# An attention and FFN kernel on one core: context loads ahead of late matrices, ternary sums ahead of int8 scales, and VectorE work given to ScalarE and GpSimd

## The chip, the cores and the metric

The kernel runs on one core of one Trainium2 chip. The metric is the device time of one execution in microseconds (us). The core has TensorE (PE; its weight loads are listed apart as PEld), VectorE (DVE), ScalarE (ACT), GpSimd (POOL) and SyncE (SP), which here only issues DMAs. The engines run side by side and order themselves by semaphores: an instruction can raise one when it is done, and an engine can wait until one has reached a value. Each engine works off its own list strictly in order, so what stands behind a waiting instruction waits too.

## The reference

Sixteen sequences of 128 tokens with 256 features (x) and as many context tokens (ctx) go through four steps, each added to x:

```python
x = x + _L0_xattn_ref(16, 128, 256, L0_xattn_w, L0_xattn_u, _layernorm(x, axis=-1), ctx_2048)   # WKV: a scan over tokens
x = x + _L0_ffn_ref(_layernorm(x, axis=-1), L0_ffn_w1, L0_ffn_b1, L0_ffn_w2, L0_ffn_b2)          # int8 FFN with GELU
x = x + _L1_xattn_ref(_layernorm(x, axis=-1), ctx_2048, L1_xattn_QW, L1_xattn_Qb, L1_xattn_KW, L1_xattn_Kb, L1_xattn_VW, L1_xattn_Vb)
x = x + _L1_ffn_ref(_layernorm(x, axis=-1), L1_ffn_w_up, L1_ffn_w_down)                          # Hadamard, ternary weights
```

The WKV step carries a numerator and a denominator over the 128 tokens of a sequence; its keys are the normalised x, its values the context. The int8 FFN quantises its whole input with one scale (the largest absolute value over 127), the weights w1 (1024 x 256) and w2 (256 x 1024) with one scale a row, and quantises the GELU's output again with one scale for the whole tensor: no second product can begin before the last GELU value is known. The second attention is softmax attention over the feature axis. The last FFN applies a Hadamard transform, quantises each token to 8 bits, multiplies with weights rounded to -1, 0 or 1 with one scale a matrix (its mean absolute value), squares the positive part, and does the same with the second matrix.

## The kernel before

The kernel has three stages. Each engine's list is written out by two planners: `stage_a` and `stage_c` take pairs of a lag and a function, and at every step call each function, in the order given, for the pair of sequences that is its lag behind. So the order in the call is the order on the engine.

**Stage A** (the WKV step) goes through eight pairs. For pair p TensorE transposes the context (`a_values`, L1081) and the normalised x (`a_keys`, L1072) into PSUM; ScalarE takes the exponential (L549); VectorE multiplies it with the values (L788) and scans numerator (L799) and denominator (L794); TensorE then brings the denominators and numerators of the pair before back (`a_back`, L1100 and L1101) and projects the context with the second attention's K and V weights (`a_project`, L1088 and L1090); ScalarE takes logarithm and exponential for the reciprocal (L561, L566) and copies the projections out (L555, L556). VectorE multiplies (`a_parts`, L805) and mixes (L812), GpSimd adds to x (L421), VectorE takes layer statistics (L821, L720), GpSimd turns them into a reciprocal root, scale and shift (L390, L392, L430, L432), ScalarE normalises (L573), and VectorE takes the largest absolute value (L832). Two pairs use PSUM in turn: before pair p, `a_values` and `a_keys` wait for `parts_ready` of pair p - 2, raised by L805. In between lie other jobs: VectorE's statistics of x in four groups (`x_group`, L710; the last group, sequences 8 to 15, in step 2), the scales of w1 and w2, and the rounding and transposing of w1. The last pair's normalisation is done on VectorE (L829), released by GpSimd's L392.

The context has four buffers, of which pair p uses two. A buffer's next load waits until the context in it has been both transposed (`vT_ready`) and projected (`kv_ready`). The SP queue issues, in this order: x of sequences 0 and 1, context 0 and 1, x 2 and 3, context 2 and 3, x 4 to 7, w1, x 8 to 11, x 12 to 15, w2, the two ternary matrices, and then in a loop context 4 to 15, each behind its two waits.

**The FFN stage** ("b") begins with the scale of the whole input: VectorE's maximum (L843), a transpose on TensorE, VectorE's L845 to L847, a broadcast on TensorE, and L849, with some matmuls on unused data in between (`keep_clock`). VectorE quantises z in quarters (`b_round`, L858; ScalarE does the third, L601); TensorE transposes each (`b_turn`), and VectorE copies the transposes out of PSUM to bf16 (`b_turned`, L863): two copies for the first half of the tokens (r = 0), two for the second. For each half, eight chunks of 128 hidden units follow: TensorE multiplies (L1176), ScalarE applies GELU (L611), VectorE takes the largest absolute value (L894, the tile `h_max`). Chunk k = 8 r + c. PSUM banks 0 to 3 hold two chunks in turn, banks 4 to 7 the transposes. Between the chunks TensorE turns the second half of z (after chunk 1), multiplies with ones to spread w2's scales and the ternary sums over all partitions (`b_spread`, after chunk `B_SPREAD`), and transposes w2 (`b_w2`, after chunks 6 to 9); VectorE computes the ternary scales (`b_ternary`) behind h_max of chunk `B_SPREAD`. Before the GELUs, ScalarE sums the absolute ternary weights (L595), rounds w2 (L598) and loads the GELU table; GpSimd adds b2 to x (L438), then rounds the first ternary matrix.

**Stage C** does the rest in a pipeline of pairs, from the second FFN scale (L843 to L849 again) on: ScalarE rounds the hidden values (L628), VectorE finishes them (L922), and so on. VectorE rounds the second ternary matrix in its first step (L903, L909) while GpSimd adds the FFN's output to x (L467). The change touches nothing in this stage.

Of the kernel before, what the change touches and what calls it, by code (L numbers as in the profile page):

```python
# [40 lines left out]
ALU = mybir.AluOpType  # L41
# [16 lines left out]

X_LOADS = (0, 2), (2, 4), (4, 8), (8, 12), (12, 16)
X_GROUPS = (0, 2), (2, 4), (4, 8), (8, 16)  # L60
B_SPREAD, B_W2 = 4, range(6, 10)
DVE_FLIES = PAIRS - 2, PAIRS - 1
LAST = PAIRS - 1

# [13 lines left out]
def build(nc, x, ctx, vectors, w_flat, consts, qkv_t, w1, w2, b2, up_t, down_t, out):  # L78
    es = ExitStack()
    with es:  # L80
# [253 lines left out]
        @block.sync  # L334
        def _(sp):
            def load_x(i):
                first, end = X_LOADS[i]
                sp.dma_start(x_all[:, first * DIM:end * DIM].rearrange("p (n d) -> p n d", d=DIM),  # L338
                             x[first:end].rearrange("n p d -> p n d")).then_inc(x_in[i], 16)

            def load_ctx(s):
                sp.dma_start(ctx_t[s], ctx[s]).then_inc(ctx_in[s], 16)

            load_x(0)
            load_ctx(0)
            load_ctx(1)
            load_x(1)
            load_ctx(2)
            load_ctx(3)
            load_x(2)  # L350
            sp.dma_start(raw_w1.rearrange("p (c i) -> p c i", i=DIM), w1.rearrange("(c p) i -> p c i", p=P)).then_inc(w1_in, 16)
            for i in range(3, len(X_LOADS)):
                load_x(i)
            sp.dma_start(raw_w2.rearrange("p (c i) -> p c i", i=HID1), w2.rearrange("(c p) i -> p c i", p=P)).then_inc(w2_in, 16)
            for i, (t, o) in enumerate(((up_t, HID2), (down_t, DIM))):
                sp.dma_start(raw_tern[:, i * HID1:(i + 1) * HID1].rearrange("p (c o) -> p c o", o=o), t.rearrange("(c p) o -> p c o", p=P)).then_inc(tern_in, 16)
            with sp.Fori(0, ROUNDS - 1) as r:
                for s, n in seqs(r):
                    sp.wait_ge(kv_ready, n + 1)
                    sp.wait_ge(vT_ready, n + 1)  # L360
                    sp.dma_start(ctx_t[s], ctx[ds(n + STREAMS, 1)].rearrange("n p d -> p (n d)")).then_inc(ctx_in[s], 16)


            def v_load(g):
                for s, n in pair_seqs(g):
                    sp.wait_ge(attn_ready, n + 1)
                    sp.dma_start(v_t[s], seq(v_all, n)).then_inc(v_in[s], 16)

            def store(g):
                for s, n in pair_seqs(g):  # L370
                    sp.wait_ge(y_ready, n + 1 + PAIR)
                    sp.dma_start(out[ds(n, 1)].rearrange("n p d -> p (n d)"), seq(x_all, n)).then_inc(stored, 16)

            sp.wait_ge(kv_copied, PAIRS)
            sp.wait_ge(kv_ready, SEQS)
            stage_c(sp, (0, v_load), (3, store))
            sp.wait_ge(stored, 16 * SEQS)

        @block.gpsimd
        def _(pool):  # L380
# [59 lines left out]
            x_group(0)  # L440
            x_group(1)
            stage_a(pool, (1, a_begin), (2, a_x2), (2, a_x2_rstd), (at_step(1), lambda: x_group(2)), (at_step(2), lambda: x_group(3)))
            pool.wait_ge(b2_in, 16)
            pool.wait_ge(qz_ready, 3)
            pool.wait_ge(qz_act, 1)
# [78 lines left out]
        def _(act):  # L524
# [64 lines left out]
            stage_a(act, (0, a_key), (1, w1_turn), (1, a_project), (0, a_exp), (1, a_log), (1, a_recip), (0, w1_round), (2, a_norm))  # L589


            act.wait_ge(s2_ready, 1)
            act.wait_ge(tern_in, 32)
            for i in range(2):
                nc.scalar.activation(tern_abs_out[:, i * HID1:(i + 1) * HID1], raw_tern[:, i * HID1:(i + 1) * HID1], ACT.Abs,  # L595
                                     accum_out=tern_sum[:, i:i + 1]).then_inc(tern_abs, 1)
            for c in range(KC):
                nc.scalar.activation(w2_rows[c][:, :], raw_w2[:, c * HID1:(c + 1) * HID1], ACT.Identity, bias=round_bias[:, :], scale=s12i[:, OC1 + c:OC1 + c + 1]).then_inc(w2_rounded, 1)  # L598
            nc.scalar.preload_act_table(ACT.Gelu)
# [4 lines left out]
            for r in range(2):  # L604
                for c in range(OC1):
                    act.wait_ge(up1_ready, r * OC1 + c + 1)
                    parts_of_chunk = 2 if r and c == OC1 - 1 else 1
                    n = HALF // parts_of_chunk
                    for i in range(parts_of_chunk):
                        src, dst = c % 2 * 2 * BANK + i * n, r * HALF + c * 2 * HALF + i * n  # L610
                        nc.scalar.activation(hid[:, dst:dst + n], psum[:, src:src + n], ACT.Gelu,  # L611
                                             bias=b1_col[:, c:c + 1], scale=s1x[:, c:c + 1]).then_inc(gelu_ready, 1)


            for u in range(4):
# [78 lines left out]
        def _(dve):  # L694
# [81 lines left out]
                link(nc.vector.tensor_scalar(s12[:, part], s12[:, part], 1.0 / QMAX, INT8_EPS, ALU.mult, ALU.max))  # L776
                nc.vector.reciprocal(s12i[:, part], s12[:, part]).then_inc(s2_ready, 1)

            def w2_diagonal():
                for c in range(KC):  # L780
                    last = nc.vector.tensor_scalar(diag_s2[:, c * P:(c + 1) * P], ident, s12[:, OC1 + c:OC1 + c + 1], None, ALU.mult)
                last.then_inc(diag_s2_ready, 1)

            def a_entries(h, p):

                dve.wait_ge(e_ready, p + 1)
# [80 lines left out]
            def b_ternary():  # L867

                dve.wait_ge(s2_spread, 1)
                link(nc.vector.tensor_scalar(tern[:, :], bank(7, 2, DIM), 1.0 / (HID2 * DIM), SCALE_MIN, ALU.mult, ALU.max))  # L870
                link(nc.vector.reciprocal(tern_i[:, :], tern[:, :]))
                link(nc.vector.scalar_tensor_tensor(gain2[:, :], tern[:, 0:1], FWHT2 * LIMIT ** 2, tern[:, 0:1], ALU.mult, ALU.mult))
                nc.vector.tensor_scalar(gain2_lim[:, :], gain2[:, :], 1.0 / LIMIT, None, ALU.mult).then_inc(gain2_ready, 1)
                link(nc.vector.tensor_tensor(gain2_out[:, :], gain2[:, :], tern[:, 1:2], ALU.mult))
                nc.vector.tensor_copy(s2_all[:, :], bank(7, DIM)).then_inc(s2_copied, 1)

            b_round(0, 0)
            b_round(0, 1)
# [1 line left out]
            b_turned(0, 1)  # L880
            nc.vector.tensor_scalar(s1x[:, :], s12[:, 0:OC1], scale_col[:, 0:1], None, ALU.mult).then_inc(s1x_ready, 1)
            b_round(1, 1)
            w2_diagonal()
            b_turned(1, 0)
            b_turned(1, 1)
            for r in range(2):
                for c in range(OC1):
                    k = r * OC1 + c
# [172 lines left out]
        def _(pe):  # L1061
# [86 lines left out]
            pe.wait_ge(mix_ready, PAIRS)  # L1148
            keep_clock(16, 1, w1T[:, 0, 0:P], w1T[:, 0, 0:BANK])
            spread_max(0, max1, max1_row, scale1, scale1_all)  # L1150
            keep_clock(4, 1, w1T[:, 0, 0:P], w1T[:, 0, 0:BANK])


            def b_free(r, half):
# [25 lines left out]
            def b_spread():  # L1180

                pe.wait_ge(tern_abs, 2)
                pe.wait_ge(diag_s2_ready, 1)
                b_free(1, 1)
                mm(bank(7, DIM), ones[:, :], diag_s2[:, :], start=True, stop=True)
                mm(bank(7, 2, DIM), ones[:, :], tern_sum[:, :], start=True, stop=True).then_inc(s2_spread, 1)

            def b_w2(u):
                pe.wait_ge(w2_rounded, KC)
                if u == 3:  # L1190
                    pe.wait_ge(s2_copied, 1)
                for o in range(2):
                    for c in range(KC):
                        at = (2 * u + o) * P
                        last = tr(bank16(4 + u, P, o * DIM + c * P), low(w2_rows[c][:, at:at + P]), ident16[:, :])
# [181 lines left out]
```

## Time and profile before

| what | us |
|---|---|
| median of three runs (lowest, highest) | 259.43 (257.58, 260.83) |
| the profiled execution | 259.62 |
| its span, first to last instruction | 257.5 |
| TensorE busy in the span | 213.5 (83%) |
| VectorE busy | 201.4 (78%) |
| ScalarE busy | 178.1 (69%) |
| GpSimd busy | 135.8 (53%) |

All rows are of the profiled execution and count from the span's start. Of its 259.62 us, 2.12 lie around the span. An engine's busy share is an average over the three stages. The granted clock is the share of TensorE's full 2.4 GHz; 0.50 is 1.2 GHz. A row of the timeline gives start, duration and instruction; an "x8" in it is several of one line merged, and its duration is from the first start to the last end. In square brackets stands how long the engine sat idle before it and what ended that.

### The profile page before, as it was taken

To read this page: it belongs to the slowest core of one execution; us is meant where nothing else is said; L and a number is where in the kernel's file an instruction comes from. 1 tells how busy PE (TensorE), PEld (TensorE's weight loads), DVE (VectorE), ACT (ScalarE), POOL (GpSimd) and SP (SyncE) were. 2 spreads that over 40 slices of the span, in tenths; PEclk is the share of its full clock that TensorE was granted. 3 is DMA by queue.
4 is the path that set the end of the run, shared out by engine and by line. 5 is a ranking of instruction groups with operands and counts; after the bars stand their busy time and mean duration, and the time that the engine had idled before them with its cause. 6 is when DMAs were issued, how large, how long until landed. Compare 5 with 4: busy or idle time off the path is not lost.

```text
span 257.5 us, 4465 instructions
## 1 busy us (share of the span) xinstructions
PE 213.5 (83%) x1474; PEld 165.4 (64%) x1474; DVE 201.4 (78%) x466; ACT 178.1 (69%) x357; POOL 135.8 (53%) x244
## 2 busy tenths in 40 slices
PE   8893969879795799977678799899999999796774
PEld 8681949768574344324356678797978788685542
DVE  4685697968799689998776766969697988688873
ACT  2464467667765689997446878899998695957602
POOL 3342363543533149980323679696969697931100
PEclk9798698979999999999999999999999999999988
DMA  5996010101000000001001000111110202010111
GB/s 167 300 374 222 1 41 25 40 20 42 3 0 0 0 4 0 0 3 41 0 0 41 23 22 0 45 42 43 41 41 5 79 4 82 0 43 0 43 41 41
DMA packets 11897, 12.34 MB, mean 48 GB/s; under 512 B 1122, under 2 KB 11364, under 8 KB 11876
## 3 DMA queue, kind: packets, MB, share of 16 engines
q1 hardware_dynamic: 11152, 11.54, 13.5%
q10 hardware_dynamic: 724, 0.53, 0.8%
q8 instruction: 12, 0.20, 0.3%
q14 instruction: 9, 0.07, 0.1%
HBM read 7.87 MB, written 2.10 MB: 39 GB/s over the span
## 4 chain that ended last, share of the span: by engine, by line
DVE 35%; POOL 20%; PE 16%; ACT 13%; SPq 5%; issue 5%; DMA 4%; DVEq 0%; POOLq 0%
DVE h_max L894 7%; DMA ctx_all<-in_ctx 4%; SPq L338 3%; POOL x_all L467 3%; POOL z_all L518 3%; POOL z_all L508 3%; POOL z_all L517 3%; POOL z_all L509 3%; DVE entries L922 3%; PE psum L1301 2%; PE psum L1222 2%; ACT z_all L573 2%; DVE a L1022 2%; POOL x_veps L390 2%; DVE z_all L1006 2%
## 5 line engine op out<-in xcount | busy, mean ns | idle before, releaser
L1100 PE MATMUL psum<-diag_bonus,entries 128*128 128x128 f32 x128 | 27.3, 318 | 5.0 <-ACT v_all L556 3.9
L1100 PEld LDWEIGHTS psum<-diag_bonus,entries 128*128 128x128 f32 x128 | 23.4, 228 | 6.8 <-ACT v_all L556 5.3
L1125 PE MATMUL psum<-w1T 128*128 128x512 bf16 x76 | 19.5, 399 | 2.3 <-DVE parts L812 2.2
L390 POOL TENSOR_TENSOR x_veps<-x_mv,ln_eps 128x2 f32<-128x2 f32 x16 | 8.2, 515 | 23.7 <-DVE x_mv L720 23.1
L611 ACT ACTIVATE hid<-psum,vecs,s1x 128x1024 f32<-128x1024 f32 (+1 forms) x17 | 18.8, 1152 | 1.4 <-PE psum L1176 1.2
L1101 PE MATMUL psum<-cst,states 128*128 128x128 f32 x64 | 19.7, 308 | 0.0
L467 POOL TENSOR_TENSOR x_all<-parts,x_all 128x256 f32<-128x256 f32 x16 | 11.9, 763 | 14.0 <-DVE parts L928 13.7
L639 ACT ACTIVATE psum<-psum,neg_max 128x256 f32<-128x256 f32 x32 | 14.3, 446 | 6.5 <-DVE neg_max L945 6.4
L628 ACT ACTIVATE hid<-hid,round_bias,scale_col 128x1024 f32<-128x1024 f32 x15 | 17.6, 1235 | 1.7 <-DVE scale_col L849 1.7
L1301 PE MATMUL psum<-cst,z_all 128*128 128x128 f32 x128 | 16.2, 280 | 3.0 <-DVE x_all L1052 3.0
L894 DVE TENSOR_REDUCE h_max<-hid 128x1 f32<-128x1024 f32 (+1 forms) x17 | 18.2, 1146 | 0.0
L1176 PE MATMUL psum<-states,w1T 128*128 128x512 bf16 x64 | 16.3, 381 | 1.5 <-ACT hid L611 1.2
L1301 PEld LDWEIGHTS psum<-cst,z_all 128*128 128x128 f32 x128 | 15.2, 195 | 3.5 <-DVE z_all L1017 3.5
L1235 PE MATMUL psum<-kT_all,log_den 128*128 128x256 f32 x64 | 15.7, 388 | 1.2 <-DVE x_all L964 0.9
L1222 PE MATMUL psum<-w2T,entries 128*128 128x256 bf16 x128 | 15.3, 273 | 0.8 <-DVE entries L922 0.8
L1251 PE MATMUL psum<-states,ctx_all 128*128 128x256 f32 x64 | 15.3, 382 | 0.5 <-ACT states L646 0.5
L680 ACT ACTIVATE z_all<-psum,round_bias,f 128x512 f32<-128x512 f32 x15 | 10.9, 786 | 6.2 <-DVE f L1031 6.2
L438 POOL TENSOR_TENSOR x_all<-x_all,b_all 128x256 f32<-128x256 f32 x16 | 11.1, 745 | 7.1 <-DVE parts L858 7.1
L1222 PEld LDWEIGHTS psum<-w2T,entries 128*128 128x128 bf16 x128 | 12.4, 98 | 3.6 <-DVE entries L922 1.3
L561 ACT ACTIVATE log_den<-psum 128x512 f32<-128x512 f32 x8 | 4.8, 597 | 13.7 <-PE psum L1101 13.7
L1235 PEld LDWEIGHTS psum<-kT_all,log_den 128*128 128x128 f32 x64 | 11.5, 190 | 3.8 <-ACT log_den L633 1.8
L1125 PEld LDWEIGHTS psum<-w1T 128*128 128x128 bf16 x76 | 7.3, 102 | 10.2 <-issue 3.6
(193 smaller groups left out, 652.8 us busy)
## 6 DMA issues: line engine op xcount, KB each, us to landing
ctx_all<-in_ctx SPq DMA_DIRECT2D x16, 128.0 KB, 2.4
hid<-in_L_ffn_w SPq DMA_DIRECT2D x2, 1024.0 KB, 10.7
ctx_all<-v_all SPq DMA_DIRECT2D x16, 128.0 KB, 2.0
out<-x_all SPq DMA_DIRECT2D x16, 128.0 KB, 1.7
x_all<-in_x SPq DMA_DIRECT2D x3, 512.0 KB, 11.5
x_all<-in_x SPq DMA_DIRECT2D x2, 256.0 KB, 4.7
raw_tern<-in_up_t SPq DMA_DIRECT2D x1, 512.0 KB, 8.3
raw_tern<-in_down_t SPq DMA_DIRECT2D x1, 512.0 KB, 10.2
```

Source lines behind the costliest of these rows:

```text
L467: nc.gpsimd.tensor_tensor(seq(x_all, n), ffn1[s], seq(x_all, n), ALU.add).then_inc(x3_ready, 1)
L611: nc.scalar.activation(hid[:, dst:dst + n], psum[:, src:src + n], ACT.Gelu, bias=b1_col[:, c:c + 1], scale=s1x[:, c:c + 1]).then_inc(gelu_ ...
L628: nc.scalar.activation(h, h, ACT.Identity, bias=round_bias[:, :], scale=scale_col[:, 3:4]).then_inc(h_rounded, 1)
L894: nc.vector.tensor_reduce(h_max[:, k + i:k + i + 1], hid[:, at:at + n], AX.X, ALU.max, apply_absolute_value=True).then_inc(h_maxed, 1)
L1100: mm(out, entry[:, 1:SPAN], diag_bonus[:, c, :], start=True, stop=False)
L1101: last = mm(out, state[:, 0:TOK], ident, start=False, stop=True, is_transpose=True)
L1125: mm(bank(b, rhs.shape[-1]), lhsT, rhs, start=True, stop=True)
L1176: last = mm(bank(c % 2 * 2 + t), w1T[:, i, c * P:(c + 1) * P], qzT[r][:, i, t * BANK:(t + 1) * BANK], start=(i == 0), stop=(i == KC - 1))
L1222: last = mm(bank(s, DIM), qh[s][:, o * P:(o + 1) * P], w2T[:, o, :], start=(o == 0), stop=(o == OC1 - 1))
L1235: last = mm(attn_bank(s, DIM, c * DIM), qT[s][:, c * P:(c + 1) * P], seq(kT_all, n), start=True, stop=True)
L1251: last = mm(attn_bank(s, DIM), v_t[s][:, k * P:(k + 1) * P], probT[s][:, k * DIM:(k + 1) * DIM], start=(k == 0), stop=(k == KC - 1))
L1301: last = mm(down_bank(s, P, j * P), fly2[s][:, j * P:(j + 1) * P], had, start=True, stop=True)
```

## The change

On the SP queue, context 4 and 5 are issued before x load 3 (sequences 8 to 11), context 6 and 7 before x load 4 (12 to 15), and w2 and the ternary matrices after that; the loop begins a round later. Each context load keeps its two waits. ScalarE sums the ternary weights before it waits for w2's scales. GpSimd, not VectorE, multiplies the identity with w2's scales, as one product of 128x256 behind its last reciprocal root of stage A. The copies of the second half's transposes (r = 1) go from VectorE to ScalarE, behind the GELUs of chunks 2 and 3. `B_SPREAD` becomes 3, its products go to bank 4 in place of 7, and the first w2 transpose waits until they are copied. Two of the clock-keeping matmuls ahead of the first transposes go.

```diff
-B_SPREAD, B_W2 = 4, range(6, 10)
+B_SPREAD, B_W2 = 3, range(6, 10)
...
-            for i in range(3, len(X_LOADS)):
-                load_x(i)
+            def next_ctx(s, n):
+                sp.wait_ge(kv_ready, n + 1)
+                sp.wait_ge(vT_ready, n + 1)
+                sp.dma_start(ctx_t[s], ctx[ds(n + STREAMS, 1)].rearrange("n p d -> p (n d)")).then_inc(ctx_in[s], 16)
+            for h in range(2):
+                for s, n in half_seqs(h, h):
+                    next_ctx(s, n)
+                load_x(3 + h)
...
-            with sp.Fori(0, ROUNDS - 1) as r:
+            with sp.Fori(1, ROUNDS - 1) as r:
                 for s, n in seqs(r):
-                    sp.wait_ge(kv_ready, n + 1)
-                    sp.wait_ge(vT_ready, n + 1)
-                    sp.dma_start(ctx_t[s], ctx[ds(n + STREAMS, 1)].rearrange("n p d -> p (n d)")).then_inc(ctx_in[s], 16)
+                    next_ctx(s, n)
...
             stage_a(pool, (1, a_begin), (2, a_x2), (2, a_x2_rstd), (at_step(1), lambda: x_group(2)), (at_step(2), lambda: x_group(3)))
+            pool.wait_ge(s2_ready, 1)
+            nc.gpsimd.tensor_tensor(diag_s2[:, :].rearrange("p (c o) -> p c o", c=KC), ident.unsqueeze(1).to_broadcast([P, KC, P]),
+                                    s12[:, OC1:OC1 + KC].unsqueeze(2).to_broadcast([P, KC, P]), ALU.mult).then_inc(diag_s2_ready, 1)
...
-            act.wait_ge(s2_ready, 1)
             act.wait_ge(tern_in, 32)
...
+            act.wait_ge(s2_ready, 1)
             for c in range(KC):
...
+                    if r == 0 and c in (2, 3):
+                        half = c - 2
+                        act.wait_ge(qz_turned, 2 + half + 1)
+                        nc.scalar.activation(qzT[1][:, :, half * BANK:(half + 1) * BANK],
+                                             bank16(4 + 2 * half, KC * 2 * BANK, 0, KC).rearrange("p (c t) -> p c t", c=KC)[:, :, 0:BANK],
+                                             ACT.Identity, bias=unround_bias[:, :], scale=LOW_SCALE).then_inc(qzT_ready, 1)
...
-            w2_diagonal()
-            b_turned(1, 0)
-            b_turned(1, 1)
...
-            keep_clock(4, 1, w1T[:, 0, 0:P], w1T[:, 0, 0:BANK])
+            keep_clock(2, 1, w1T[:, 0, 0:P], w1T[:, 0, 0:BANK])
...
-                b_free(1, 1)
-                mm(bank(7, DIM), ones[:, :], diag_s2[:, :], start=True, stop=True)
-                mm(bank(7, 2, DIM), ones[:, :], tern_sum[:, :], start=True, stop=True).then_inc(s2_spread, 1)
+                b_free(1, 0)
+                mm(bank(4, DIM), ones[:, :], diag_s2[:, :], start=True, stop=True)
+                mm(bank(4, 2, DIM), ones[:, :], tern_sum[:, :], start=True, stop=True).then_inc(s2_spread, 1)
...
-                if u == 3:
+                if u == 0:
                     pe.wait_ge(s2_copied, 1)
+                if u == 2:
+                    b_free(1, 1)
```

## Rows read from the trace of the kernel before

**Rows 1.** The chain that ended last, in order of time: start, us, what.

```profile
14.88 9.43 DMA ctx_all<-in_ctx
...
103.91 12.46 DVE h_max L894 x12
```

**Rows 2.** Timeline of the SP queue: context loads 4 to 11.

```profile
14.88 29.39 SPq L361 DMA_DIRECT2D ctx_all<-in_ctx  x8
```

**Rows 3.** Timeline of stage A, pairs 1 to 3, on all engines.

```profile
19.18 0.61 PE L1090 MATMUL psum<-qkvT,ctx_all 128*128 128x128 f32 x4
...
19.99 1.18 DVE L805 TENSOR_TENSOR parts<-psum,recip 128x1024 f32<-128x1024 f32 x1
...
22.52 0.58 ACT L556 ACTIVATE v_all<-psum 128x512 f32<-128x512 f32 x1
...
23.34 1.26 POOL L421 TENSOR_TENSOR x_all<-x_all,parts 128x512 f32<-128x512 f32 x1
...
24.45 1.08 PE L1081 MATMUL psum<-cst,ctx_all 128*128 128x128 f32 x4 [3.33 <-DMA ctx_all<-in_ctx]
...
26.00 1.11 PE L1072 MATMUL psum<-cst,kn_all 128*128 128x128 f32 x4
...
27.78 0.69 DVE L788 TENSOR_TENSOR entries<-entries,psum 128x512 f32<-128x512 f32 x1 [4.74 <-ACT entries L549]
28.38 0.75 DVE L821 BATCH_NORM_STATS2 x_stats<-x_all 128x6 f32<-128x256 f32 x2
...
30.55 2.69 DVE L710 BATCH_NORM_STATS2 x_stats<-x_all 128x6 f32<-128x256 f32 x8
...
35.99 0.66 PE L1072 MATMUL psum<-cst,kn_all 128*128 128x128 f32 x4
...
38.60 0.75 DVE L821 BATCH_NORM_STATS2 x_stats<-x_all 128x6 f32<-128x256 f32 x2 [0.53 <-POOL x_all L421]
...
42.11 1.23 DVE L805 TENSOR_TENSOR parts<-psum,recip 128x1024 f32<-128x1024 f32 x1 [1.25 <-PE psum L1101]
```

**Rows 4.** The page's 40 slices: what the DMA moved in each.

```profile
GB/s 167 300 374 222 1 41 25 40 20 42 3 0 0 0 4 0 0 3 41 0 0 41 23 22 0 45 42 43 41 41 5 79 4 82 0 43 0 43 41 41
```

**Rows 5.** Windows: PE, PEld, DVE, ACT, POOL busy; granted clock, DMA share, GB/s.

```profile
24.40:27.00 2.60, 2.55 (x11) 1.84 (x12) 0.00 (x0) 0.00 (x0) 0.20 (x1) 0.50 0.03 9
```

**Rows 6.** DMA issues of x, sequences 4 to 15: KB each, median us to landing.

```profile
x_all<-in_x SPq DMA_DIRECT2D x3, 512.0 KB, 11.5
```

**Rows 7.** Timeline from the end of stage A through the FFN stage.

```profile
86.59 0.73 DVE L829 TENSOR_SCALAR z_all<-x_all,x_mv,x_rstd 128x256 f32<-128x256 f32 x2 [0.83 <-POOL x_rstd L392]
...
93.53 2.30 ACT L611 ACTIVATE hid<-psum,vecs,s1x 128x1024 f32<-128x1024 f32 x2 [0.73 <-PE psum L1176]
...
94.75 1.29 DVE L863 TENSOR_SCALAR states<-psum 128x1024 bf16<-128x1024 f16 x2 [0.82 <-PE psum L1168]
...
95.96 5.71 DVE L894 TENSOR_REDUCE h_max<-hid 128x1 f32<-128x1024 f32 x5
96.06 3.54 ACT L611 ACTIVATE hid<-psum,vecs,s1x 128x1024 f32<-128x1024 f32 x3 [0.24 <-PE psum L1176]
...
99.83 13.13 ACT L611 ACTIVATE hid<-psum,vecs,s1x 128x1024 f32<-128x1024 f32 x12 [0.23 <-PE psum L1176]
...
118.22 5.78 ACT L628 ACTIVATE hid<-hid,round_bias,scale_col 128x1024 f32<-128x1024 f32 x5 [1.65 <-DVE scale_col L849]
```

**Rows 8.** Groups by line and shape, 80 to 118 us: busy us, mean ns.

```profile
L438 POOL TENSOR_TENSOR x_all<-x_all,b_all 128x256 f32<-128x256 f32 x16 | 11.1, 745 | 7.1 <-DVE parts L858 7.1
...
L617 ACT ACTIVATE w2T<-psum,unround_bias 128x512 bf16<-128x512 f16 x4 | 2.4, 698 | 0.0
```

**Rows 9.** Timeline of the first step of stage C, VectorE and GpSimd.

```profile
120.70 0.75 DVE L903 TENSOR_SCALAR raw_tern<-raw_tern,tern_i 128x1024 f32<-128x1024 f32 x1
...
121.99 1.87 POOL L467 TENSOR_TENSOR x_all<-parts,x_all 128x256 f32<-128x256 f32 x2 [6.75 <-DVE parts L928]
122.28 0.99 DVE L909 TENSOR_SCALAR raw_tern<-raw_tern 128x1024 f32<-128x1024 f32 x1
```

More of the change, by code:

```diff
@@ L777, in w2_scales @@
                 nc.vector.reciprocal(s12i[:, part], s12[:, part]).then_inc(s2_ready, 1)
[L779 to L782, printed above, removed]
             def a_entries(h, p):
@@ L869, in b_ternary @@
                 dve.wait_ge(s2_spread, 1)
-                link(nc.vector.tensor_scalar(tern[:, :], bank(7, 2, DIM), 1.0 / (HID2 * DIM), SCALE_MIN, ALU.mult, ALU.max))
+                link(nc.vector.tensor_scalar(tern[:, :], bank(4, 2, DIM), 1.0 / (HID2 * DIM), SCALE_MIN, ALU.mult, ALU.max))
                 link(nc.vector.reciprocal(tern_i[:, :], tern[:, :]))
@@ L874, in b_ternary @@
                 link(nc.vector.tensor_tensor(gain2_out[:, :], gain2[:, :], tern[:, 1:2], ALU.mult))
-                nc.vector.tensor_copy(s2_all[:, :], bank(7, DIM)).then_inc(s2_copied, 1)
+                nc.vector.tensor_copy(s2_all[:, :], bank(4, DIM)).then_inc(s2_copied, 1)
             b_round(0, 0)
```

## The prediction

> **What bounds the kernel now.** I read the chain of work that ended last first, because the engines' shares of busy time average over three stages (WKV attention, int8 FFN, the pipelined rest). Its longest single piece is no computation: 9.43 us, from 14.88, in which the chain is a DMA that brings context into its buffer [rows 1]. The queue's timeline tells why it is late: SP issues it only after the last x loads, w2 and the two ternary matrices, at 14.88 [rows 2], and it lands behind all of them; the DMA moves 374 GB/s in the slice from 12.9 to 19.3 us [rows 4]. The engines' timeline shows the price: TensorE begins to transpose pair 2's context (L1081) at 24.45 after 3.33 us of idleness ended by this DMA, and VectorE sits 4.74 us until L788 at 27.78 [rows 3]. From there VectorE is almost continuously busy to 33.9 and the chain goes VectorE, GpSimd, ScalarE, VectorE, once a pair, to the end of the stage.
>
> In the FFN stage the chain is VectorE's h_max: twelve of them from 103.91 to 116.37 [rows 1]. GELU on ScalarE ends at 112.96 (99.83 + 13.13) [rows 7], so VectorE runs 3.4 us behind it.
>
> **Stage A: context ahead of late matrices.** ctx 4 and 5 now go out as soon as pair 0's projections are done, well before pair 1's (19.79), and have only the first x loads, w1 and ScalarE's small loads ahead, 3.15 MB by their sizes. The page's slices of 6.44 us move 167 and 300 GB/s, 3.0 MB by 12.9, then 374 [rows 4]: they are through by about 13.3, and the context lands near 15. So the DMA is no longer what ends last at L1081. Next comes the bank: pair 2's banks are pair 0's, free when L805 ends at 21.17 (19.99 + 1.18) [rows 3]. From L1081's start to L1072's end TensorE took 2.66 us in that step (24.45 to 27.11), at a granted clock of 0.50, the 1.2 GHz level [rows 3, 5]; one pair later its L1072 part took 0.66 in place of 1.11 [rows 3], so the whole takes 2.66 x 0.66 / 1.11 = 1.58 at full clock. TensorE will have paused only from 21.1 on, not 3.3 us, so I take the faster: 21.25 + 1.58 = 22.8. ScalarE is free of L556 at 23.10 (22.52 + 0.58), so its exponential ends near 23.7 and L788 starts at 23.75, not 27.78: 4.03 us earlier. Then L821 must wait for GpSimd's L421, which ends at 24.60 (23.34 + 1.26): it starts at 24.65 in place of 28.38, 3.73 earlier. What follows on VectorE (den scan, the eight L710, parts) is in order and moves by 3.73. One step on I expect a loss. TensorE, early and at the faster clock, ends pair 2's projections some 3 us (an estimate) before VectorE frees pair 1's banks near 31.3, and idles about as long as the 3.33 after which the rows show 0.50; at that level pair 3's keys come 1.1 us later (2.66 against 1.58). ScalarE and L788 then start about 0.95 late, of which 0.53 is taken up by the wait for GpSimd that VectorE has behind it (38.60) [rows 3]: 0.4 stays. So stage A moves by 3.73 at full clock and 3.3 at half; I take **-3.5**, ends -4.03 and -3.2.
>
> What this moves: x load 3 goes out after ctx 5, load 4 after ctx 7, which waits for pair 1's projections (L1090 ends at 19.79, [rows 3]). Load 4 is thus issued near 20.6, far later than before. It is needed when L710 reaches sequence 12: the eight start at 30.55 - 3.73 = 26.8, four of them take 1.35, so at 28.15. With ctx 7 it is 0.65 MB, 1.7 us at 374 GB/s [rows 4], and lands near 24 to 25. If it shared the DMA evenly with w2 and the ternary matrices behind it, 2.75 MB would take 7.3 us: 28. So nothing here, at most 0.6. w2 and the ternary matrices land by 30 and are read only at the end of the stage. The loop's context loads follow them, and the first is needed a step after pair 3's, near 40.
>
> **FFN stage.** (a) The ternary sums run on ScalarE before s2 is ready. ScalarE's path there ends in GELU 0, which at 93.53 waits for TensorE [rows 7]: 0. Two fewer clock-keeping matmuls free TensorE earlier for transposes that wait for VectorE's quantised z anyway: 0; should the clock fall to 0.50 there, about what it costs pair 2's keys, +1.1.
>
> (b) The diagonal on GpSimd. VectorE loses two small multiplies, which stood before h_max 0. But GpSimd's next instruction after its last rsqrt is now this 128x256 product, and the same rsqrt releases VectorE's L829 at 86.59 [rows 7], which stands on the chain. The rows show such a meeting: L903 took 0.75 alone, L909, of the same shape, took 0.99 beside two GpSimd additions of 128x256, which took 1.87 together [rows 9] against 0.745 each elsewhere [rows 8]. So the two engines hold each other up. Bounds 0 (VectorE is first) and +0.74 (a whole GpSimd product); both start together here, with some 0.25 of start-up hidden, so I take **+0.5**. The Trainium skill's "SBUF — State Buffer", section "Who interferes with whom", says that the shared pair of ports is an exclusive lock held for an instruction, and that whoever issues second blocks. By that rule the term would be 0 or about 0.74, and the time 256.2 or 256.9; rows 9 agree in kind, since both engines lost time there.
>
> (c) qzT's second half. VectorE loses two copies of 0.65 (1.29 together, plus 0.82 of waiting for TensorE [rows 7]); with the diagonal gone it is free for h_max 0 as soon as GELU 0 ends: 94.73 in place of 95.96, 1.23 earlier. ScalarE gets them between GELU 2, 3 and 4. No such copy of 1024 from PSUM to bf16 stands in the trace: its like with 512 takes 0.698 [rows 8], so between 0.70 and 1.40; nearest by shape is GELU itself, 1024 from PSUM, at a pitch of 1.16 (2.30 for two, 3.54 for three) [rows 7]. I take 1.16. In the old frame: GELU 2 ends at 97.22 (as before, 96.06 start), copy to 98.4, GELU 3 to 99.55, copy to 100.7, GELU 4 to 101.87. h_max 0, 1, 2 (1.14 each: 5.71 for five [rows 7]) run 94.73 to 97.01 and 97.27 to 98.41; h_max 3 must wait for GELU 3: 99.60 to 100.74. The ternary scales, now behind h_max 3, take 2.2 (from 101.67, where five h_max end, to 103.91 [rows 1]), to 102.95; then one chunk more than the twelve pieces of before, 1.14 + 12.5 = 13.65: **116.6 against 116.37, +0.25**. The head start of 1.23 is lost in front of h_max 3, since ScalarE does slowly what VectorE did fast. With 0.70 a copy the end is 116.15 (-0.2), with 1.40 116.85 (+0.5). The first w2 transpose now waits for the scales (102.95); GELU 5 to 7 are fed in time, within 0.2. ScalarE's last GELU ends near 115.0, and its w2T copies and table load end 2.0 later than before, near 118.6: it waited 1.65 for the FFN scale [rows 7], now for nothing, and is some 0.2 behind the scale; VectorE, which needs ScalarE's first rounded chunk only after its own first, covers that: 0.
>
> **Sum.** -3.5 + 0.5 + 0.25 = -2.75, against the profiled execution of 259.62 (span 257.5 and 2.12 around it, which stay): 256.9. The median of the three runs is 0.19 lower, 259.43: 256.7.
>
> **Rivals.**
> 1. The FFN stage keeps its head start (copies cheap or placed in idle time, no meeting on L829). For: VectorE is the bound there and loses the diagonal and 1.29 us of copies. Against: ScalarE has hardly any gaps between GELUs, 0.23 at 99.83. Then -4.0 - 1.2 = -5.2: 254.2.
> 2. Slower: x load 4 lands late. One place, L710 at sequence 12, in order on VectorE, so all of stage A waits. The three loads of 512 KB took 11.5 us from issue to landing (median) [rows 6]; from 20.6 that is 32.1, 3.95 after need: -2.75 + 3.95 = +1.2, 260.6. It decides from a landing after 30.9 on. Against: those 11.5 us lay behind 2 to 3 MB, this load behind 0.13. The Trainium skill's "DMA: Bandwidth & Descriptors", section "Queues, rings and completion order", says that on each engine descriptors are consumed in ring order, so what is issued behind load 4 would not delay it; no row here shows the order of two loads.
> 3. The clock eats the gain: TensorE, idle longer in steps 3 and 4, stays at 0.50 in stretches that the trace does not show. One such stretch costs VectorE 1.25 us of waiting for num at L805 (42.11) [rows 3]; two more, 2.5: -2.75 + 2.5, 259.2, nothing to be measured. Against: a wait at L805 counts only where VectorE, not ScalarE, ends last in the step. That the change does nothing, because another load ends last, would give the same.
>
> **How the numbers follow.** The forecast gets 0.68, rival 1 0.14, rival 2 0.06, rival 3 0.12. The forecast's own bounds: low -4.03 + 0 - 0.2 = -4.2, 255.2; high -3.2 + 0.74 + 0.5 + 0.6 = -1.4, 258.0. With the 1.1 of a fallen clock it would end at 259.1. The range, 254.0 to 259.0, reaches down to rival 1 and up to there, and leaves out rivals 2 and 3. A measurement of this kernel can tell about 2%, 5.2 us, from no change. Under 254.2: half of rival 1 and a tail of the forecast with copies in gaps, 0.14. Over 264.6: rival 2 would need 4 us more, 0.02. Within: 0.84.
>
> **What would show it.** Right: L1081's third group starts near 21.3 with no DMA as its releaser; L788's wait of 4.74 is under 1; the first FFN max (L843 of z_max) 3 to 3.5 earlier; a wait of about 1 us in front of h_max 3 for GELU; L829 longer than 0.73 for two; from there to the end the same length. Wrong: L710 waiting on a DMA (rival 2); den and num at 0.50 with VectorE waiting over 2 us at L805 (rival 3); h_max ended a microsecond sooner after the FFN's first max than before (rival 1). The forecast fails if stage A gains under 2 us or the FFN stage changes by more than 1.2 either way.

## The result and the profile after

The changed kernel takes 258.35 us (median of 20 runs, 256.12 to 260.72), the kernel before, in 20 runs beside it, 260.78 (257.58 to 263.15). The ratio is 0.9925, 95% interval 0.9899 to 0.9951: a gain of 1.95 us (0.0075 x 260.78), between 1.3 and 2.6. The medians, 2.43 apart, are of all runs, the ratio of the fast ones alone. The forecast was 2.75. That looks like a small miss, but it is the sum of two larger ones of opposite sign, which the stages show.

The profiled execution after took 257.43 us, span 255.6. Its timeline of the SP queue and of the engines in stage A, the lines that answer to [rows 2] and [rows 3] (start, us, instruction, in brackets the idle time before it and what ended it; line numbers have moved: L805 is now L816, L788 L799, L821 L832, L1081 L1089, L710 L726, L894 L902, L829 L840 and L872 L883):

```profile
13.30 2.05 SPq L357 DMA_DIRECT2D ctx_all<-in_ctx  x2
...
21.63 0.43 SPq L338 DMA_DIRECT2D x_all<-in_x  x1
...
21.84 1.18 DVE L816 TENSOR_TENSOR parts<-psum,recip 128x1024 f32<-128x1024 f32 x1
...
23.08 0.66 PE L1089 MATMUL psum<-cst,ctx_all 128*128 128x128 f32 x4
...
25.48 0.69 DVE L799 TENSOR_TENSOR entries<-entries,psum 128x512 f32<-128x512 f32 x1 [0.58 <-ACT entries L559]
26.50 0.75 DVE L832 BATCH_NORM_STATS2 x_stats<-x_all 128x6 f32<-128x256 f32 x2 [0.34 <-POOL x_all L428]
28.68 2.68 DVE L726 BATCH_NORM_STATS2 x_stats<-x_all 128x6 f32<-128x256 f32 x8
...
33.20 1.12 PE L1089 MATMUL psum<-cst,ctx_all 128*128 128x128 f32 x4 [3.04 <-DVE parts L816]
...
36.56 0.69 DVE L799 TENSOR_TENSOR entries<-entries,psum 128x512 f32<-128x512 f32 x1 [0.97 <-ACT entries L559]
37.17 0.75 DVE L832 BATCH_NORM_STATS2 x_stats<-x_all 128x6 f32<-128x256 f32 x2
```

The DMA no longer releases pair 2's transposes: they start at 23.08, 0.06 us after L816 has freed pair 0's banks at 23.02 (21.84 + 1.18). VectorE's wait at pair 2 has gone from 4.74 to 0.58. The eight L726 wait for no DMA, though x load 4 went out only at 21.63. But the banks came free 1.85 us later than the 21.17 of before, and so VectorE's L832 is 1.88 earlier than before (26.50 against 28.38), not 3.73. One step on it is 1.43 earlier (37.17 against 38.60): 0.45 is lost there, where TensorE, after 3.04 us of idleness, begins pair 3's transposes at the lower clock. The windows of that stretch (PE, PEld, DVE, ACT, POOL busy; granted clock, DMA share, GB/s):

```profile
33.20:36.00 2.80, 2.80 (x12) 1.97 (x13) 2.39 (x3) 0.46 (x2) 2.64 (x5) 0.50 0.00 0
```

Why were the banks late? The opening was: TensorE and VectorE need the identity matrix, and the timeline of VectorE's opening shows its arrival. First before, then after:

```profile
5.12 0.41 DVE L739 TENSOR_TENSOR steps<-steps_i,cst 2x256 bf16<-2x256 int32 x1 [0.53 <-DMA cst<-in_constants]
```

```profile
6.09 0.46 DVE L755 TENSOR_TENSOR steps<-steps_i,cst 2x256 bf16<-2x256 int32 x1 [1.50 <-DMA cst<-in_constants]
```

The loads ahead of it are issued alike in both kernels, yet it is in a microsecond later (0.97). The other 0.88 of the 1.85 is lost on the way from there to the banks, in which pair 1's transposes (L1089) took 1.06 us at the lower clock, before 0.69 (L1081). Whether the late identity is the change or chance is the question of the experiments.

The FFN stage after, in the timeline, beside [rows 7]:

```profile
85.06 0.61 POOL L451 TENSOR_TENSOR diag_s<-cst,s 128x256 f32<-128x256 f32 x1
...
85.12 1.02 DVE L840 TENSOR_SCALAR z_all<-x_all,x_mv,x_rstd 128x256 f32<-128x256 f32 x2 [0.83 <-POOL x_rstd L399]
...
86.90 0.17 DVE L854 TENSOR_REDUCE maxes<-z_max 128x1 f32<-128x16 f32 x1
...
93.57 2.35 DVE L902 TENSOR_REDUCE h_max<-hid 128x1 f32<-128x1024 f32 x2 [1.23 <-ACT hid L621]
...
95.98 1.10 ACT L626 ACTIVATE states<-psum,unround_bias 128x1024 bf16<-128x1024 f16 x1
96.11 1.22 DVE L902 TENSOR_REDUCE h_max<-hid 128x1 f32<-128x1024 f32 x1 [0.19 <-ACT hid L621]
...
98.21 1.22 DVE L902 TENSOR_REDUCE h_max<-hid 128x1 f32<-128x1024 f32 x1 [0.88 <-ACT hid L621]
...
99.73 0.35 DVE L883 SCALAR_TENSOR_TENSOR gain<-tern 128x1 f32<-128x1 f32 x1
...
101.14 13.66 DVE L902 TENSOR_REDUCE h_max<-hid 128x1 f32<-128x1024 f32 x13
114.84 0.17 DVE L854 TENSOR_REDUCE maxes<-h_max 128x1 f32<-128x17 f32 x1
```

The same two maxima in the timeline before:

```profile
88.09 0.17 DVE L843 TENSOR_REDUCE maxes<-z_max 128x1 f32<-128x16 f32 x1
...
116.39 0.17 DVE L843 TENSOR_REDUCE maxes<-h_max 128x1 f32<-128x17 f32 x1
```

GpSimd's diagonal and VectorE's normalisation run at the same time, and VectorE's pair takes 1.02 in place of 0.73. h_max 0 starts 6.67 us after the first FFN max (86.90) in place of 7.87, so the head start is there, and it is lost as forecast: VectorE waits 0.19 us for GELU 2 and 0.88 for GELU 3, which stands behind ScalarE's first copy. From the first FFN max to the second (114.84) it is 27.94 us, before 28.30.

### The profile page after: what moved, and what is told of

It reads as the page before. It is cut to its first block, busy times and chain, and to the rows that moved or that the text cites. A ratio compares the mean times of both kernels' runs of the same rounds, so it can differ in the third digit from the quotient of the medians.

```text
span 255.6 us, 4440 instructions
## 1 busy us (share of the span) xinstructions
PE 210.1 (82%) x1465; PEld 163.1 (64%) x1472; DVE 200.3 (78%) x462; ACT 179.8 (70%) x359; POOL 135.8 (53%) x245
## 3 DMA queue, kind: packets, MB, share of 16 engines
HBM read 7.87 MB, written 2.10 MB: 39 GB/s over the span
## 4 chain that ended last, share of the span: by engine, by line
DVE 27%; POOL 17%; PE 12%; ACT 6%; issue 3%; DVEq 0%
DVE h_max L902 6%; POOL x_all L477 3%; POOL z_all L528 3%; POOL z_all L518 3%; POOL z_all L527 3%; POOL z_all L519 3%; DVE entries L930 3%; PE psum L1311 2%; DVE a L1030 2%; DVE z_all L1014 2%; DVE kn_all L741 2%; PE psum L1245 2%; PE psum L1232 1%; POOL kn_all L489 1%; DVE x_stats L941 1%
## 5 line engine op out<-in xcount | busy, mean ns | idle before, releaser
L1108 PE MATMUL psum<-diag_bonus,entries 128*128 128x128 f32 x128 | 25.8, 306 | 4.7 <-ACT v_all L566 4.0
L1108 PEld LDWEIGHTS psum<-diag_bonus,entries 128*128 128x128 f32 x128 | 22.2, 217 | 6.4 <-ACT v_all L566 6.3
L902 DVE TENSOR_REDUCE h_max<-hid 128x1 f32<-128x1024 f32 (+1 forms) x17 | 18.4, 1153 | 2.3 <-ACT hid L621 2.3
L1109 PE MATMUL psum<-cst,states 128*128 128x128 f32 x64 | 19.1, 299 | 0.0
L1133 PE MATMUL psum<-w1T 128*128 128x512 bf16 x69 | 16.7, 379 | 2.5 <-DVE parts L823 2.2
L1261 PEld LDWEIGHTS psum<-states,ctx_all 128*128 128x128 f32 x64 | 11.5, 190 | 2.2 <-issue 0.9
L1014 DVE TENSOR_TENSOR z_all<-psum,z_all 128x512 f32<-128x512 f32 x16 | 10.5, 689 | 3.1 <-ACT z_all L690 3.1
```

The source lines that it names most:

```text
L902: nc.vector.tensor_reduce(h_max[:, k + i:k + i + 1], hid[:, at:at + n], AX.X, ALU.max, apply_absolute_value=True).then_inc(h_maxed, 1)
L1108: mm(out, entry[:, 1:SPAN], diag_bonus[:, c, :], start=True, stop=False)
L1109: last = mm(out, state[:, 0:TOK], ident, start=False, stop=True, is_transpose=True)
L1133: mm(bank(b, rhs.shape[-1]), lhsT, rhs, start=True, stop=True)
L1261: last = mm(attn_bank(s, DIM), v_t[s][:, k * P:(k + 1) * P], probT[s][:, k * DIM:(k + 1) * DIM], start=(k == 0), stop=(k == KC - 1))
```

## The experiments

I had two theories on stage A. A, cover: before, pair 2 waited for a load that lands by the DMA queue alone, so whatever the opening lost was hidden under that wait; with the wait gone the opening goes straight through to the end. B: the new order itself slows the opening. And one on the FFN stage: ScalarE gives back what VectorE gains.

**The same kernels again.** `before_again`, the kernel before; no edit.

> The kernel before, once more, to see how much its opening varies. Theory A (cover): the time at which VectorE's first L805 ends (21.17 in the first trace) varies by 1 us or more from run to run, yet L788 of pair 2 still starts near 27.8, since the context load that it waits for lands by the DMA queue alone. Theory B (the reorder itself slows the opening): L805 ends near 21.2 again, identity in by 5.1.

`after_again`, the changed kernel; no edit.

> The changed kernel, once more. Theory A: the first parts product ends anywhere between 21 and 23.1, and pair 2's L799 starts 2.3 to 2.6 behind it, so its start varies with the opening. Theory B: it ends near 23.0 again, with the identity matrix in at 6.1.

**One half of the change each.** `queue_only` is the kernel before with the new SP order, `ffn_only` the changed kernel with the old one:

```diff
 # queue_only
-            for i in range(3, len(X_LOADS)):
-                load_x(i)
...
+            for h in range(2):
+                for s, n in half_seqs(h, h):
+                    next_ctx(s, n)
+                load_x(3 + h)
...
 # ffn_only: the reverse of it, on the changed kernel
```

> Only the SP queue's new order. Theory A: ratio 0.988 to 0.994, stage A 1.4 to 3.4 us shorter by how early the opening is; the FFN stage as long as before (28.3 us from the first FFN max's end to the last h_max). Theory B: the opening is about 1.9 us later than in the kernel before, and stage A gains under 2 us in every profile.

> All of the change but the SP order. My step for the FFN stage: +0.3 to +0.75 us, ratio 1.001 to 1.003, L829's pair of products 1.0 in place of 0.73. Rival: the head start is kept and the stage is 1.2 us shorter, ratio 0.995.

These four, with the two first profiles and two later ones, in one table (us from the span's start; the identity by VectorE's first instruction that needs it; the banks by the end of the first L805; pair 2 by the start of its transposes; the FFN stage from the first L843 to the second):

| kernel | SP order | identity | banks free | pair 2 | first FFN max | FFN stage |
|---|---|---|---|---|---|---|
| before | old | 5.12 | 21.17 | 24.45 | 88.09 | 28.30 |
| before_again | old | 6.02 | 21.98 | 24.48 | 88.19 | 30.06 |
| ffn_only | old | 5.80 | 21.78 | 24.41 | 87.73 | 27.92 |
| one_input | old | 6.06 | 22.10 | 24.82 | 88.39 | 27.35 |
| queue_only | new | 6.14 | 23.40 | 23.45 | 87.34 | 29.44 |
| after | new | 6.09 | 23.02 | 23.08 | 86.90 | 27.94 |
| after_again | new | 6.37 | 22.12 | 22.17 | 86.65 | 27.93 |
| diag_late | new | 6.25 | 22.22 | 22.28 | 86.51 | 28.04 |

With the old order pair 2 starts at 24.4 to 24.8 whenever the banks come; with the new one it starts 0.05 to 0.06 behind them. Theory A holds at pair 2 in every row. Before's second profile shows the wait with a later opening (timeline of TensorE and VectorE):

```profile
20.80 1.18 DVE L805 TENSOR_TENSOR parts<-psum,recip 128x1024 f32<-128x1024 f32 x1
...
24.48 0.74 PE L1081 MATMUL psum<-cst,ctx_all 128*128 128x128 f32 x4 [2.13 <-DMA ctx_all<-in_ctx]
```

Several numbers that I had expected missed. In `before_again` the banks came only 0.81 us later, not 1 or more, and L788 of pair 2 started at 26.79, not near 27.8: TensorE had been idle for 2.13 us and not for 3.33, and L1081 took 0.74, not 1.08. In `queue_only` the first FFN max came 0.75 us earlier than in the first profile of before, not 1.4 to 3.4, the FFN stage took 29.44, not 28.3, and the opening was 2.2 us late, much as theory B had it. In `ffn_only` the FFN stage was 0.38 us shorter than in that profile, not 0.3 to 0.75 longer; L834's pair took 1.02, as expected.

The 21.17 that my prediction rests on is the earliest of all eight. In time the queue alone gives 0.9894 (0.9795 to 0.9994), which is where theory A had it, and the FFN part 0.9977 (0.9916 to 1.0037), where I had expected 1.001 to 1.003; both are too wide to split the gain by time. Theory B is not out by these rows: the new order's identities, 6.09 to 6.37, all lie above the old order's, and so do its banks.

**A longer and a shorter opening.** `slow_open_before` and `slow_open_after` put four memsets of a tile that is overwritten later into VectorE's opening:

```diff
+            for i in range(4):
+                nc.vector.memset(z_all[:, i * BANK:(i + 1) * BANK], 0.0)
             dve.wait_ge(vec_in, 32)
```

> The kernel before with four memsets of 128x512 (0.49 us each, about 2.0 in all) put on VectorE in the opening, behind the identity's arrival; they write a tile that is overwritten later. Theory A (the late context load covers the opening): pair 2's context transposes still begin near 24.5, since pair 0's banks, free at 21.2 to 22 so far, come free at 23.2 to 24.0; the time rises by 0 to 0.5 us, ratio 0.998 to 1.003. Rival (the opening is on the path of both kernels): +2.0 us, ratio 1.008.

> The changed kernel with the same four memsets. Theory A: nothing covers the opening here, so pair 2's transposes begin when pair 0's banks come free, 2 us later than without (24 to 25), the first FFN max comes 2 us later than the 86.6 to 86.9 so far, and the time is 260.0 to 260.7, ratio against the kernel before 0.998 to 1.003. Rival: the two kernels lose the same.

`ident_first` (on the changed kernel) and `ident_before` (the same on the kernel before) shorten it:

```diff
+            act.dma_start(ident, consts[:, 0:P]).then_inc(ident_in, 16)
             act.dma_start(vecs[:, :], vectors).then_inc(vec_in, 16)
...
-            act.dma_start(ident, consts[:, 0:P]).then_inc(ident_in, 16)
...
-            act.dma_start(b2_all[:, :], b2.rearrange("(a c) -> a c", a=1).to_broadcast([P, DIM])).then_inc(b2_in, 16)
-            act.dma_start(cst[:, P:3 * P], consts[:, P:3 * P]).then_inc(cst_in, 16)
...
-            stage_a(act, (0, a_key), (1, w1_turn), (1, a_project), (0, a_exp), (1, a_log), (1, a_recip), (0, w1_round), (2, a_norm))
+            stage_a(act, (at_step(2), late_loads), (0, a_key), (1, w1_turn), (1, a_project), (0, a_exp), (1, a_log), (1, a_recip), (0, w1_round), (2, a_norm))
```

where `late_loads` holds the two loads taken out above.

> The changed kernel with the identity first on ScalarE's queue, and the b2 and Hadamard loads (256 KB) issued in step 2, out of the opening's way. Theory A: the identity is in near 5.0 and x 2 and 3 near 9.0, the opening is 1 us shorter and all of it shows: first FFN max 85.8, ratio 0.988 to 0.990. Rival (the opening is covered by something else): ratio 0.9925 as without.

> The kernel before with the shorter opening only (identity first on ScalarE's queue, b2 and Hadamard loads in step 2). Theory A (cover): pair 0's banks come free near 20, but pair 2's transposes still begin near 24, at best 0.7 us sooner since 256 KB have left the queue's way; first FFN max 87.3 to 88.2, ratio 0.996 to 1.0, against a gain of 3.5 us that the same edit gave the changed kernel. Rival: it gains 3 us here too, ratio 0.988.

| kernel | SP order | identity | banks free | pair 2 | first FFN max | ratio (95%) |
|---|---|---|---|---|---|---|
| slow_open_before | old | 6.47 | 26.08 | 26.13 | 90.02 | 1.012 (1.0024 to 1.0216) |
| slow_open_after | new | 6.08 | 25.14 | 25.19 | 89.05 | 0.9989 (0.9944 to 1.0033) |
| ident_before | old | 4.90 | 19.74 | 22.32 | 86.19 | 0.9959 (0.9918 to 1.0) |
| ident_first | new | 4.86 | 19.71 | 19.77 | 83.24 | 0.9827 (0.9761 to 0.9894) |

The slow opening of the changed kernel came as theory A had it: its first FFN max is 2.2 to 2.4 us later. That of the kernel before missed its number: the banks came 4.1 to 4.9 us later, not 2, and so they passed the cover; its ratio, 1.012, is above the 0.998 to 1.003 of theory A and nearer to the rival's 1.008. The memsets took 2.11; for much of the rest TensorE ran at the lower clock after 3.00 us of idleness (0.55 of full speed from 9 to 14 us). But that shows the cover's size: with the banks at 26.08 the old order waits for no DMA at pair 2 either, and then its first FFN max stands behind the new order's by 0.97, which is about the 0.94 between their banks. So with this slow opening the new order has nothing left to give at pair 2. (The whole times of the two lie 1.3% apart all the same, 3.4 us; 1.5 of that is the FFN stage, 29.44 against 27.93.) With a short opening the banks are alike (19.74 and 19.71), so the order does not slow the opening, and `slow_open_before`, in the old order, has the latest identity of all, 6.47: theory B falls here. The old order then waits for the load again, the timeline of `ident_before` shows, then of `ident_first`:

```profile
22.32 0.95 PE L1083 MATMUL psum<-cst,ctx_all 128*128 128x128 f32 x4 [2.62 <-DMA ctx_all<-in_ctx]
```

```profile
19.77 0.66 PE L1091 MATMUL psum<-cst,ctx_all 128*128 128x128 f32 x4
```

and the change is worth 2.95 us at the first FFN max (86.19 - 83.24) and 3.4 in time ((0.9959 - 0.9827) x 260.78). In time that holds the FFN stage too, 27.93 against 29.93 in these profiles. The same edit gives the new order 2.6 us (0.9925 - 0.9827) and the old one 1.1, whose interval reaches to 0; at the first FFN max it gives 3.4 to 3.7 and 1.9 to 2.0. Both were more than I had expected. The load of `ident_before` landed 2.1 us earlier, not 0.7, and its first FFN max, 86.19, lies before my 87.3 to 88.2. `ident_first` reached 83.24 and 0.9827 where I had 85.8 and 0.988 to 0.990: its identity came only 1.2 to 1.5 us earlier, its banks 2.4 to 3.3. The edit also takes 256 KB out of the opening's way, and the two halves were not tried apart.

**The FFN stage.** `copies_dve` is the changed kernel with the two copies back on VectorE:

```diff
-                    if r == 0 and c in (2, 3):
-                        half = c - 2
...
             b_round(1, 1)
+            b_turned(1, 0)
+            b_turned(1, 1)
             for r in range(2):
```

> The changed kernel with the two copies of the second half's transposes back on VectorE. My step: ScalarE's copies give back what VectorE gains, so the FFN stage (first max to second, 27.93 with the copies on ScalarE) stays within 0.4: h_max 0 starts 0.8 later, but h_max 3 no longer waits for GELU 3. Rival: the move gained about 1.2 us, so the stage is 29.1.

Ratio 0.9939 (0.9881 to 0.9997), not to be told from the change's. In its profile the stage took 29.22, which is the rival's number and not mine, but the place is not one that I had in mind: h_max 0 came 1.2 later, the wait for GELU 3 went, and h_max 3 ended 12.46 us after the first FFN max, with the copies on ScalarE 12.53. But TensorE then stood before the first w2 transpose until s2_all, behind the ternary scales, was copied, ran at 0.50 of its clock from 101 to 103, and GELU starved (timeline of TensorE and ScalarE):

```profile
100.64 0.22 PE L1201 MATMUL psum<-ident,ctx_all 128*128 128x128 f16 x1 [1.88 <-DVE s_all L880]
...
102.82 1.20 ACT L621 ACTIVATE hid<-psum,vecs,s1x 128x1024 f32<-128x1024 f32 x1 [2.81 <-PE psum L1180]
```

So by h_max 3 the copies on ScalarE have given back VectorE's gain, but they also let the new wait of the w2 transposes (`u == 0`) pass unseen. This is one profile, and the ratio does not show it.

`diag_late` holds GpSimd's diagonal back until VectorE has normalised the last pair:

```diff
             pool.wait_ge(s2_ready, 1)
+            pool.wait_ge(z_ready, SEQS)
             nc.gpsimd.tensor_tensor(diag_s2[:, :].rearrange("p (c o) -> p c o", c=KC), ident.unsqueeze(1).to_broadcast([P, KC, P]),
```

> The changed kernel with GpSimd's diagonal held back until VectorE has normalised the last pair. If the two engines hold each other up there, VectorE's two products go back from 1.02 to 0.73, and the way from the rsqrt to the first FFN max shortens by 0.29; if VectorE is slow there for another reason it stays 1.02.

The pair is back at 0.73, as the timeline shows, so the meeting costs 0.29:

```profile
85.02 0.73 DVE L841 TENSOR_SCALAR z_all<-x_all,x_mv,x_rstd 128x256 f32<-128x256 f32 x2 [0.83 <-POOL x_rstd L399]
```

What remained was the spread of the FFN stage: where its code is the old one, 28.30 (before), 29.44 (`queue_only` and `slow_open_before`), 29.93 (`ident_before`) and 30.06 (`before_again`), 29.4 on the mean; with the changed one 27.92 to 28.04 in six profiles. So the 28.30 of the first profile is the shortest of five, and what the change gains here is 1.5 us on the mean, or 1.1 without the two longest. In `queue_only` the timeline of TensorE and VectorE shows one cause: four clock-keeping matmuls at the lower clock take 1.89, before 1.04, and hold the transposes, which take 1.86 in place of 1.28, and VectorE waits 1.06. `slow_open_before` shows the same.

```profile
88.88 1.89 PE L1131 MATMUL psum<-w1T 128*128 128x512 bf16 x4
90.56 1.86 PE L1174 MATMUL psum<-ident,entries 128*128 128x128 f16 x16
...
91.66 1.49 DVE L869 TENSOR_SCALAR states<-psum 128x1024 bf16<-128x1024 f16 x2 [1.06 <-PE psum L1174]
```

In `before_again` the timeline of VectorE and GpSimd shows another:

```profile
97.45 7.59 POOL L438 TENSOR_TENSOR x_all<-x_all,b_all 128x256 f32<-128x256 f32 x11
...
102.20 2.86 DVE L872 SCALAR_TENSOR_TENSOR gain<-tern 128x1 f32<-128x1 f32 x1
```

A product of one element a partition took 2.86 us and ended at 105.06, when GpSimd's additions ended (105.04). L874, which also reads two tensors, took 0.15 after that; beside the additions it took 0.58 in the first profile. In `ident_before` the product took 2.84 and ended with the additions as well. `one_input`, the kernel before with this and L874 written so that only one operand is a tensor:

```diff
-                link(nc.vector.scalar_tensor_tensor(gain2[:, :], tern[:, 0:1], FWHT2 * LIMIT ** 2, tern[:, 0:1], ALU.mult, ALU.mult))
+                link(nc.vector.tensor_scalar(gain2[:, :], tern[:, 0:1], tern[:, 0:1], FWHT2 * LIMIT ** 2, ALU.mult, ALU.mult))
...
-                link(nc.vector.tensor_tensor(gain2_out[:, :], gain2[:, :], tern[:, 1:2], ALU.mult))
+                link(nc.vector.tensor_scalar(gain2_out[:, :], gain2[:, :], tern[:, 1:2], None, ALU.mult))
```

> The kernel before with the two VectorE operations of the ternary scales that read two SBUF tensors (L872, L874) written with one SBUF tensor and a scalar operand. If it is GpSimd's additions that hold them up (0.79 and 2.86 us were seen for one element a partition, the latter ending when GpSimd's additions end), both take 0.13 to 0.2 in every profile, h_max after the ternary scales starts 1.0 us earlier or more, and the FFN stage (28.3 and 30.06 so far) is 27.2 to 27.6. If they are slow for another reason, nothing changes.

```profile
102.28 0.21 DVE L872 TENSOR_SCALAR gain<-tern 128x1 f32<-128x1 f32 x1
...
102.59 0.20 DVE L874 TENSOR_SCALAR gain_out<-gain,tern 128x1 f32<-128x1 f32 x1
```

The timeline shows 0.21 and 0.20 beside the same additions, and the stage takes 27.35, as expected, less than with the change. So it is GpSimd's additions that hold up the form with two tensors. In time it is 0.9979 (0.9944 to 1.0014), within noise.

**All together.** `best` joins `ident_first`, `diag_late` and `one_input` on the changed kernel (the diffs above).

> The changed kernel with the shorter opening, the diagonal held back, and the ternary scales with one SBUF tensor each. Theory: -3.5 us for the opening as measured, -0.3 for the diagonal, -0.4 to -0.5 for the scales: FFN stage 27.4, first FFN max near 83, ratio 0.978 to 0.982.

0.9826 (0.9775 to 0.9878), 255.72 us: as good as `ident_first` alone (0.9827) and faster than both kernels, but the last two edits add nothing that can be measured. Its ratio just misses the 0.978 to 0.982 that I had expected, and its first FFN max came at 83.90, not near 83; its FFN stage took 27.65 in place of 27.93, not 27.4.

## Why the prediction was right and wrong, step by step

- **What ends last at pair 2.** Right: after the change it is the bank, not the DMA, in every profile with the new order.
- **How much that is: -3.5.** This term failed. It took the 21.17 at which pair 0's banks came free, in the one trace, as fixed. Over the eight profiles of the first table it lies between 21.17 and 23.40, and the load's landing, 24.4 to 24.8, does not move with it. At pair 2 the gain is landing less banks: 1.8 us between the mean starts of the two orders. With 0.29 taken off where the diagonal's meeting is in it (`ffn_only`, after, `after_again`), the mean first FFN max of the four old-order rows is 88.03 and of the four new ones 86.71: stage A gained 1.3, not 3.5. The prediction had named a gain under 2 us there as the sign that it fails.
- **The loss one step on, 0.4.** It came out at 0.45 in the first profile after, by luck. From L832 of pair 2 to that of pair 3 it is 10.67 there, but 10.21 in `after_again`, 10.22 in `diag_late` and 10.22 before, and 10.66 in `ffn_only`, which has the old order. Where it is 10.7, pair 3's context transposes took 1.1 us, in the other three 0.66. So it comes and goes with TensorE's clock under either order.
- **x load 4.** Right: the three loads of 512 KB now took 3.6 us to land (median, DMA issues of the profile after) and no L726 waited, so rival 2 did not come. The Trainium skill's "DMA: Bandwidth & Descriptors", section "Queues, rings and completion order", says that on each engine descriptors are consumed in ring order; no run here tests the order.
- **The clock (rival 3).** It did not come in the changed kernel, only `queue_only` has one wait of 2.06: VectorE's waits for the numerators before L816 are 1.22 and 1.35 us in the profile after, 1.25 and 1.35 at L805 before, and a third of 1.35 stands in `before_again` and in `after_again`.
- **The diagonal, +0.5.** Right in kind, too large: +0.29. The 0.25 of hidden start-up in it came from no row. VectorE's first product began 0.06 behind GpSimd's, took 0.70 in place of 0.41 and ended about 0.15 after it; GpSimd's took 0.61, not 0.74. By the Trainium skill's "SBUF — State Buffer", section "Who interferes with whom", the engine that issues first gets the shared pair for its whole instruction and the other blocks. The trace agrees in the order of the ends, but the cost, 0.29, is neither 0 nor a whole instruction, as the prediction read that rule.
- **The copies, +0.25.** The mechanism was right: the head start was 1.20 (forecast 1.23) and 1.07 of it went in waiting for GELU 2 and 3 (forecast 0.26 + 1.19). Two sizes were off: the ternary scales behind h_max 3 took 1.7 to 1.8 us in place of 2.2, since L883 took 0.35, not 0.79, and ScalarE's copies 1.0 each in place of 1.16. Beside the first profile before, the stage came out at -0.36, and with the diagonal at -0.07, against the +0.75 of my sum.
- **The old stage's length, and the clock-keeping matmuls at 0.** This failed too. The sum measured the stage against the 28.30 of one trace, the shortest of five. The other four lose 1.1 us behind four clock-keeping matmuls at the lower clock, or 1.6 to 1.8 in a stage in which the product of the ternary scales waits for the additions' end, and no profile of the changed stage shows either. On the mean it gained 1.5 us (1.1 without the two longest), 1.2 (0.8) with the diagonal. That is near the 1.2 of rival 1, but not by its way, since the head start was lost. No run changed the number of the matmuls alone, and why L883, the same product, met no long wait is open.

So stage A gained some 2.2 us less than forecast and the FFN stage 1.6 to 2.0 more. That the total came within 0.8 us of the measured gain (2.75 - 1.95) is luck. The parts as measured, 1.3 and 0.8 to 1.2, make 2.1 to 2.5, within the interval of 1.3 to 2.6. The step that failed is the same in both: a single trace gave the length of a wait that varies, and the sum took it as fixed.

## What to carry to other kernels

When a wait goes, what it hid comes into view: ask for the time of the next releaser in several executions, not in one, above all if it hangs on DMAs at the start. Here the order of loads was worth about 3 us at the first FFN max with a short opening, and nothing at pair 2 once the opening was 4 us late, so shorten the opening first (a 64 KB identity ahead, and 256 KB that nobody needs yet behind, gave 2.6 us more). The same goes for a stage's length: compare several profiles of each kernel before a change gets the credit. Moving small work to another engine can give back what it saves: here the copies held up the GELUs and the diagonal met VectorE's normalisation.

## What I had not expected of the hardware

An operation of VectorE on one element a partition, with both inputs in SBUF, took 2.86 us in one execution and 2.84 in another (`ident_before`), both times to the end of a row of GpSimd additions and past several of them, and 0.34 to 0.79 in others, also beside such additions; with one tensor input it took 0.21. Why the wait is long in some executions alone is open. The Trainium skill's "SBUF — State Buffer", section "Who interferes with whom", names this meeting of two SBUF inputs and a GpSimd operation that reads SBUF; the runs agree, and the wait here was longer than one GpSimd addition (0.74 on the mean). GpSimd's 128x256 product took 0.61, less than its additions of the same size.
